# Seven portions of indirect gathers moved forward by half a chunk in a recommender kernel

## The diff under test

A step has eight places for gathers of a tile, two in each chunk. Before, the portions of a tile started behind layer 1 of chunk 2 (fields 0 to 4) and the last five fields, 34 to 38, came behind layer 1 of chunk 1 of the tile that follows; the place behind layer 0 of chunk 2 was empty. Now they start behind layer 0 of chunk 2, end behind layer 0 of chunk 1, and the place behind layer 1 of chunk 1 is empty. The sizes change from 5, 6, 5, 6, 5, 7, 5 to 6, 5, 6, 5, 6, 5, 6. For tile 1, of which 16 fields are gathered ahead of the steps as before, the other four portions keep their places (6, 6, 6 and 5 fields for 6, 5, 7 and 5). The number of gathers, their waits and everything on the other engines stay.

```diff
-GATHER = (0, 5, 11, 16, 22, 27, 34, F)
-GATHERED_AHEAD = 3
+GATHER = (0, 6, 11, 17, 22, 28, 33, F)
+GATHER_AHEAD = 16
+GATHER_SECOND = (GATHER_AHEAD, 22, 28, 34, F)
...
             def gather_part(bt, q, layer):
-                part = (2 * (q - 2) + layer - 1) if q >= 2 else GATHERED_AHEAD + 2 * q + layer
-                if part >= 0:
-                    tile = bt + 2 if q >= 2 else bt + 1
-                    if tile_after_next(bt) if q >= 2 else more(bt):
-                        gather(tile, GATHER[part], GATHER[part + 1])
+                part = 2 * ((q + 2) % CPB) + layer
+                if q < 2 and first_tile(bt):
+                    gather(1, GATHER_SECOND[2 * q + layer], GATHER_SECOND[2 * q + layer + 1])
+                elif q < 2 and part < len(GATHER) - 1 and more(bt):
+                    gather(bt + 1, GATHER[part], GATHER[part + 1])
+                elif q >= 2 and tile_after_next(bt):
+                    gather(bt + 2, GATHER[part], GATHER[part + 1])
...
             gather(0, 0, F)
             pool.wait_ge(cyclic_made, CYCLES)
-            gather(1, 0, GATHER[GATHERED_AHEAD])
+            gather(1, 0, GATHER_AHEAD)
             steps(pool, step)
```

## The computation

```python
B, F, D = (1024, 39, 16)
e = jnp.stack([tbl_0[ids[:, 0]], ..., tbl_38[ids[:, 38]]], axis=1)     # [B, F, D]
h = x = e
for i, (W, b) in enumerate(zip(Ws, bs)):                                # 128 outputs each
    z = jnp.einsum('bfd,bgd->bfgd', x, h)
    cur = jax.nn.relu(jnp.einsum('bfgd,fgl->bld', z, Wr) + b[None, :, None])
    if i != n - 1:
        h, direct = cur[:, :L // 2], cur[:, L // 2:]
    else:
        direct = cur
    outs.append(direct)
z = jnp.concatenate(outs, axis=1).sum(-1)
h = jnp.concatenate([z, dense_ctx], axis=1)
h = jnp.maximum(h @ W_top1 + b_top1, 0.0)
h = jnp.maximum(h @ W_top2 + b_top2, 0.0)
y = h @ W_top3
```

## The kernel as it stood

| | |
|---|---|
| time before, median of 3 | 1362.77 us (1362.3 to 1364.1) |
| profiled execution, its own time | 1366.7 us |
| its span | 1364.9 us |
| mean granted TensorE clock | 0.975 |
| PE busy | 1228.6 us (90%) |
| DVE busy | 1161.6 us (85%) |
| POOL busy | 981.9 us (72%) |
| ACT busy | 712.2 us (52%) |
| POOL indirect gathers | 312, 296.7 us busy, 951 ns of one |

### Its profile

The page is one execution under the profiler, slowest core; times in us unless marked ns, Lnnn a source line. Parts: engine busy times, 40 slices in busy tenths (PEclk is TensorE's granted clock), DMA queues, the critical chain, the costliest instruction groups (busy, mean ns, idle before and its releaser), DMA issues.

```text
span 1364.9 us, 15882 instructions
## 1 busy us (share of the span) xinstructions
PE 1228.6 (90%) x4412; PEld 799.4 (59%) x4412; DVE 1161.6 (85%) x1097; ACT 712.2 (52%) x877; POOL 981.9 (72%) x649
## 2 busy tenths in 40 slices
PE   0389799998998989998999989999899998999997
PEld 0245566665665656665666666666566665666665
DVE  2189799997998779999799979999799997999995
ACT  0245655554555455555555565555455646555553
POOL 7678768884886848986689776888488875564663
PEclk9989899998999989999999989999899998999998
DMA  6265666553666435666455556655366663555640
GB/s 162 55 220 197 214 220 205 177 188 106 216 222 222 150 106 191 218 221 223 136 189 181 179 201 220 201 177 180 109 220 221 223 220 108 185 192 178 220 154 1
DMA packets 116267, 245.97 MB, mean 180 GB/s; under 512 B 11314, under 2 KB 23587, under 8 KB 112260
## 3 DMA queue, kind: packets, MB, share of 16 engines
q1 hardware_dynamic: 99364, 238.40, 50.1%
q0 software_dynamic: 9984, 2.58, 2.6%
q10 hardware_dynamic: 6880, 4.53, 1.3%
HBM read 232.68 MB, written 12.78 MB: 180 GB/s over the span
## 4 chain that ended last, share of the span: by engine, by line
PE 45%; DVE 22%; issue 14%; ACT 8%; DMA 5%; POOL 5%; DVEq 1%; ACTq 1%; POOLq 0%; SPq 0%
PE acc L811 15%; PE acc L805 10%; PE acc L821 9%; DVE zfull L690 9%; PE acc L793 7%; ACT zhigh L543 4%; DVE zlow L702 4%; POOL emb L417 4%; DMA emb<-in_tbl,idx 4%; DVE zp L694 4%; ACT h L552 2%; DVE zlast L708 2%; DVE zp L687 2%; POOL zlow L440 1%; DVE ztile L685 1%
## 5 line engine op out<-in xcount | busy, mean ns | idle before, releaser
L440 POOL TENSOR_TENSOR zlow<-zfull,zhigh 128x1024 fp32r<-128x1024 f32 x256 | 609.9, 2397 | 265.1 <-ACT zhigh L543 234.4
L811 PE MATMUL acc<-zhigh,whigh 128*128 128x512 f32 x896 | 399.9, 446 | 65.5 <-ACT zhigh L543 64.4
L417 POOL DMA_INDIRECT emb<-in_tbl,idx x312 | 296.7, 951 | 101.3 <-issue 80.5
L811 PE MATMUL acc<-zhigh,wlow 128*128 128x512 f32 x896 | 362.8, 405 | 0.0
L821 PE MATMUL acc<-zlow,whigh 128*128 128x512 f32 x896 | 321.4, 452 | 5.0 <-POOL zlow L440 5.0
L543 ACT ACTIVATE zhigh<-zp 128x1024 fp32r<-128x1024 f32 x192 | 196.6, 1024 | 213.9 <-DVE zp L694 165.9
L690 DVE TENSOR_TENSOR zfull<-xb,h 128x1024 f32<-128x1024 f32 x256 | 305.9, 1215 | 2.0
L543 ACT ACTIVATE zhigh<-zfull 128x1024 fp32r<-128x1024 f32 x256 | 270.8, 1058 | 62.1 <-DVE zfull L690 48.3
L702 DVE TENSOR_TENSOR zlow<-zp,zhigh 128x1024 fp32r<-128x1024 f32 x192 | 234.2, 1220 | 78.3 <-PE acc L821 54.0
L811 PEld LDWEIGHTS acc<-zhigh,whigh 128*128 128x128 f32 x896 | 175.2, 196 | 159.7 <-ACT zhigh L543 117.5
L694 DVE TENSOR_TENSOR zp<-xb,h 128x1024 f32<-128x1024 f32 x192 | 235.9, 1229 | 12.0
(11 more groups left out here) (84 smaller groups left out, 641.5 us busy)
## 6 DMA issues: line engine op xcount, KB each, us to landing
xb<-x_dram SPq DMA_DIRECT2D x128, 1024.0 KB, 6.5
z<-x_dram SPq DMA_DIRECT2D x31, 1792.0 KB, 9.5
xb<-x_dram SPq DMA_DIRECT2D x32, 768.0 KB, 4.4
x_dram<-xdup SPq DMA_DIRECT2D x32, 390.0 KB
xb<-x_dram SPq DMA_DIRECT2D x64, 128.0 KB, 4.5
emb<-in_tbl,idx POOLq DMA_INDIRECT x312, 4.6
xb<-in_w ACTq DMA_DIRECT2D x14, 128.0 KB
wt_sb<-in_wt ACTq DMA_DIRECT2D x2, 512.0 KB
```

Of the source, the lines that this page charges most:

```text
L417: pool.indirect_dma_start(out=emb[:, f * D:(f + 1) * D], out_offset=None, in_=tables[f], in_offset=bass.IndirectOffsetOnAxis(ap=idx[:, f:f ...
L440: pool.tensor_tensor(zlow[:, grp.slot, :, :], zfull[:, grp.pool_slot, :, :], zhigh[:, grp.slot, :, :].bitcast(FP32), ALU.subtract).then_in ...
L811: ins = pe.matmul(bank, part[:, k, i, :], zhigh[:, grp.slot, i, :], start=False, stop=False)
```

## Measured

The edit saved 3.1% of the run time.

The changed kernel takes 1320.39 us (median, 1319.84 to 1320.91), beside 1362.53 us for the kernel before in the same comparison: a ratio of 0.9689 with a 95% interval of 0.9672 to 0.9706, or 42.1 us less. The forecast was 1327 us, within 1317 to 1337.

A forecast was written before the change was run, and what follows sets the result against it. TensorE, busy 90% of the span, was taken to set the pace, held once a batch tile by late gathers. Six tiles at 5.9 us give 35 us, so 1362.8 - 35 = 1327 us, expected between 1317 and 1337 us.

The forecast's parts named there:

- The stall at the copy: Chunk 2, once a batch tile: ScalarE waits 4.93 us for the last gathers, TensorE stands 5.04 us; gone in six of seven tiles.
- the better of two bounds: Layer 0 ends, chunk 1 to 2 against the next interval: at most 45.5 - 37.7 - 1.95 = 5.9 us a tile comes back.
- the tower's matmuls: Between the layer 0 ends of chunks 1 and 2: at least 1.95 us of the difference is the tower's and stays.
- The other bound: Chunk 2 stall, idle time and clock added: 5.04 + 0.27 x 10 = 7.7 us a tile, 46 us in all, giving 1317 us.
- the clock term: The 10 us after TensorE's stand in chunk 2, at mean clock 0.73 of full speed: 0.27 x 10 us lost.
- Tile 1: The one of seven tiles copied in the steps whose last portion stays where it was; it keeps its stall.
- GpSimd's new gathers: Six behind layer 0 of chunk 2, about 1.25 us each, 7.5 us, within 10.30 us of idle time; should delay no low part.
- The feared wait: Next tile's first gather waits for copies or indices, holding TensorE: 7 us lost per tile gives 1369 us; slower had chance 0.02.

## Looking back

### Why the prediction was right, and what it missed

**The stall at the copy, confirmed.** The forecast said that once a batch tile ScalarE waits for the last gathers, that TensorE stands some 5 us for it and restarts at a lowered clock, and that both go where the last portion is issued half a chunk earlier. This is the main cause of the measured outcome: with the last five gathers of the six later tiles put back in their old place, and two others moved by one place, the changed kernel took 1356.8 us for 1320.4, so the early last portion is worth 36.4 us of the 42.1.

**The size of one stall, right by the better of two bounds.** The forecast took 5.9 us a stall. It compared the interval between the ends of layer 0 in chunks 1 and 2 with the next one and took the tower's matmuls off; measured were 5.8 to 6.2 us. The other bound, idle time and lost clock added up, said 7.7 us. It was too high in both terms, as the windows of that interval show, before and then after (us, PE, PEld, DVE, ACT, POOL busy, PEclk, DMA share, GB/s):

```profile
617.52:663.05 45.53, 40.49 (x147) 27.04 (x146) 36.66 (x34) 25.11 (x32) 29.17 (x18) 0.93 0.49 166
```

```profile
595.37:635.05 39.68, 38.57 (x147) 25.11 (x146) 36.67 (x34) 25.08 (x32) 27.11 (x16) 1.00 0.53 190
```

PE's busy time for the same 147 matmuls fell by 40.49 - 38.57 = 1.9 us, where the clock term had said 2.7. Its idle time fell from 5.0 to 1.1 us, not to nothing: ScalarE's copies, about 4 us in each tile, now meet the high parts without the pause ahead of them, and TensorE waits 0.33 and 0.71 us for high parts there. That the better bound came out to a tenth is partly luck. The next interval of the kernel after, 37.69 us long, holds 36.36 us of PE's work. So the interval in question has 2.2 us more work than its yardstick, where the forecast had taken 1.95, and 0.2 us less idle time than the yardstick's 1.3, and the two cancel.

**Tile 1, confirmed.** The forecast left tile 1 its stall, as its last portion did not move. TensorE still stands 5.63 us there.

**GpSimd's new gathers, confirmed.** Six gathers behind layer 0 of chunk 2 were to fit in 10.30 us of idle time; 2.60 us of it are left. The feared wait of the first of them for the copies or for its indices did not come. The copies ended at about 628.0 us and the first gather ran at 630.5 us without a wait. The indices are loaded earlier too, since their load waits for the same last landing. It was issued at 616.5 us and took 8.9 us to land, for 1.7 us before, so the indices were there 5.1 us ahead.

**The missed term.** The forecast counted the six stalls and nothing else, 35 us, and said 1327 us; 42.1 us came, of which the stalls are 36.4. The rest, some 6 us, is one late gather. It was in neither bound, and the time stayed inside the stated range only since the range reached down to the bound of 7.7 us a stall, which did not hold: that is luck. Before, the 144th gather of the launch issued 7.72 us late behind layer 1 of chunk 0, where GpSimd has no slack, and TensorE stood 5.04 us; the interval around it was 46.3 us, for 39.4 after, when the change had put it behind layer 0, where it waits 3.12 us and delays nothing. Two runs bear this out. With the last portion put back, and this gather still behind layer 0, the time stayed 6.4 us under that of before (4.6 to 7.8 us). With sizes that made this gather the third behind layer 1 it waited 7.97 us, TensorE stood 6.54 us, and the kernel took 1329.9 us, 9.5 more than the changed one. A look at the same interval in each tile of the trace of before would have shown 46.3 us in tile 2 and 39.0 to 39.3 in every other tile from tile 1 on.

**The sizes, not weighed in the forecast.** With the old sizes in the new places the kernel took 1330.8 us. The evened sizes did not win anything against the kernel before, which had five gathers behind layer 1 of chunk 3 and of chunk 0, the two tight places, but without them the move would have put six behind layer 1 of chunk 3 and seven behind layer 1 of chunk 0, and given up 10.4 us. By the intervals the six cost 1.2 us and the seven 0.5 us in each tile, while six behind layer 1 of chunk 2 cost nothing. The forecast had read the new portions as free by GpSimd's idle time at one place only.

**What stays open.** Why it is the 144th and the 257th gather, 113 apart, was not found. In six traces there are seven cases with others of their portion ahead of them. They waited 3.1 to 3.2 us behind layer 0 and 7.7 to 8.0 us behind layer 1. As first of a portion they waited 0.8 us behind layer 0 and not at all behind layer 1. The length goes with the landing of the gather ahead. In the five of these cases for which the trace gives that landing, it came 6.9 to 7.1 us after its issue at the long waits and 2.2 to 2.3 us at the short ones, and the late gather issued 1.8 us behind it each time. That the landing in turn depends on the load of the DMA engines is read from the windows (0.91 of their time busy ahead of the wait of 7.72 us and 0.64 in it, 0.03 and 0.57 at that of 3.12 us) and was not tried by itself. The 0.8 us of a first gather are not explained by this, as the gather ahead had been issued 13.8 us earlier. Whether it goes with the count of gathers or with the field and tile was not tried either, since these two never parted in any of the kernels. The Trainium skill, in "DMA: Bandwidth & Descriptors", section on SWDGE vs HWDGE vs iDMA, says that GpSimd computes descriptors in software and appends them to rings that the DMA engines drain. A wait for room in such a ring could look like this, but no run here shows it.

### What to carry to other kernels

Where a copy waits for the last of many small transfers, place that last issue a full phase ahead of its reader, here half a chunk earlier, and spread the issues by the slack of the engine that issues them: here eight or nine behind layer 0 of chunk 1 were free, and six behind layer 1 of chunk 2 or of chunk 0, while a sixth behind layer 1 of chunk 3 cost about 1.2 us each time. The slack is thus to be read at every place that gets more issues, not at one. Size a stall by the interval between two equal marks with and without it, since that holds the clock's cost and what comes back in small waits; and compare that interval in all laps of a loop, for a single lap can hide a second cause.

### What was not expected of the hardware

- The issue of an indirect gather on GpSimd takes 0.95 us, with 0.30 us between two of a portion. The 144th and the 257th of a launch are the exception in all six traces: where others of their portion were ahead of them they waited up to 7.97 us and 3.15 us, and in the five cases where it can be read they issued 1.8 us after the gather ahead had landed.
- The restart after the 5 us stand, in windows of the kernel before:

```profile
649.00:652.00 3.00, 2.96 (x7) 2.34 (x8) 0.00 (x0) 3.00 (x6) 2.93 (x2) 0.50 0.00 0
652.00:654.00 2.00, 2.00 (x6) 1.52 (x6) 0.29 (x1) 2.00 (x3) 2.00 (x2) 0.50 0.00 0
654.00:656.00 2.00, 2.00 (x10) 1.60 (x9) 1.97 (x2) 1.11 (x2) 1.50 (x2) 0.90 0.00 0
```

  After 5.0 us without a matmul TensorE ran at 0.50 of full speed, that is at 1.2 GHz, for the 5 us of the first two windows. The third has a mean of 0.90, and from 656 to 659 us the granted clock is 1.00, that is 2.4 GHz. Matmuls of 512 columns in the split float32 followed each other every 0.43 us at the lower clock and every 0.23 us else; PE's busy time over the whole interval was 1.9 us longer than in the kernel after. The Trainium skill, "TensorE: Matmul & The Clock Gate", Part 1, names two states, cold at 1.2 and warm at 2.4 GHz; the trace agrees, with 0.50 in the first two of these windows and 1.00 in those of the kernel after.
